# Transposes of the probabilities that move 113 columns of the identity over 113 partitions, not 128, in a fused convolution and window-attention kernel

## The chip, the cores and the metric

The kernel runs on the 8 cores of one Trainium2 chip. Each core computes 4 of the 32 images and exchanges nothing with the others. The time is that of the device, in microseconds, for the slowest core; it is the median of several executions. The profile shows one execution on the slowest core.

## The reference, cut to what matters

The input is `x`, 32 images of 56 x 56 positions with 128 channels, in float32. First comes a depthwise 3 x 3 convolution, then one block of shifted-window attention with an MLP:

```python
x = depthwise_conv3x3(x, kernel with its centre set to 0) + x
y = layernorm(x) * norm1_w + norm1_b
y = roll(y, (-3, -3)); win = y cut into 8 x 8 windows of 7 x 7 positions   # N = 49 tokens
q, k, v = win @ qkv_w.T                                                # 8 heads of 16
attn = softmax(q @ k.T * 16**-0.5 + bias[head] + shift_mask[window])   # 49 x 49
out = (attn @ v) @ proj_w.T + proj_b, windows put back, rolled back
x = x + out
z = layernorm(x) * norm2_w + norm2_b
x = x + gelu(z @ fc1_w.T + fc1_b) @ fc2_w.T + fc2_b                      # hidden 512
```

## The kernel before, in words

The unit of work is a strip: one row of eight windows, 8 x 49 = 392 positions (`TOK`). A core has 4 images of 8 strips, 32 in all (`STRIPS`). Channels lie on the 128 partitions, and positions in the free dimension, except in the scores and the probabilities.

The program gives each engine its own loop, `for t in range(STEPS): step(t)`. Within a step every engine does a fixed list of operations, each for its own strip (`t`, `t - 1`, `t - 2` and so on), so about five strips are in work at once. No planner orders anything: the order on each engine is the written list, and the engines meet only through semaphores. An engine that waits holds up all that is behind it in its list.

What the engines do for one strip:

- SyncE loads x (three copies shifted by a column) and stores the output.
- VectorE does the eight taps of the convolution (`tap_0` to `tap_7`, lines 654 to 661; the last strip of an image takes nine rows of sums instead of seven), `add_table` (line 721: scores plus bias and mask, from PSUM banks 0 to 3 to SBUF), row maxima, row sums, reciprocals (lines 742 and 752), the normalisations and the residuals (line 759: the first, line 770: the output).
- GpSimd (POOL) subtracts the maxima, multiplies by the reciprocals (`probabilities_0` line 360, `probabilities_1` line 365) and makes the low parts of the operands that are split in two (lines 344 and 370).
- ScalarE does squares, logarithms and exponentials of the layernorms, copies out of PSUM, the exponentials of the softmax and the gelus; it loads a table of functions twice a step (lines 536 and 539).
- TensorE does all products. Most are float32, two records each (lines 866 and 870, 943 to 951, 991 to 1002); those of `q`, `k` and `fc1` are float32r (lines 875 to 883, 956 to 984).

The probabilities of a strip lie in `prob[128, 2, 32, 64]`: on the partitions the queries of two windows, the even window on 0 to 48 and the odd one on 64 to 112; in the free dimension 32 rows (4 groups `g` x 4 window pairs `p` x 2 head parities `e`) of 64 elements, 49 keys and 15 zeros. The product with `v` needs the keys on the partitions. So `transposes(n, g, to)` turns a group: four instructions, each with one pair's 128 columns of `prob` (2 x 64) as weights, with the identity as the moving operand, into a bank of PSUM: keys of the two parities on partitions 0 to 48 and 64 to 112, queries in the columns.

Four groups make 16 transposes a strip, in this order on TensorE: `transposes_0` and `transposes_1` (banks 6 and 7), which wait for `probabilities_0`; `scores` of the next strip; `transposes_2` (bank 4), which waits for `probabilities_1`; and, first in the next step, `transposes_3` (bank 5). Behind it come `fc1_2`, `fc1_0`, `fc1_1`, `fc1_3`, `prob_by_v` and the rest. `fc1_1` (first product at line 964) writes bank 4, so it waits for the copy that empties it.

The copies into `prob_t` are ScalarE's. `copy_prob_t_0` (line 481) waits for `transposes_1` and empties banks 6 and 7; `gelu_set` (line 536) loads the gelu table; `copy_prob_t_1` (line 487) waits for `transposes_3` and empties banks 4 and 5. Both read columns 0 to 48 and 64 to 112 of each 128 (`[:, :, 0:N]` of rows of 64). The list of ScalarE begins, and the wait of `fc1_1` reads:

```python
                on(copy_prob_t_0, t - 5)
                on(gelu_set, t - 6)
                on(copy_prob_t_1, t - 5)
                on(gelu_2, t - 6)
...
            def fc1_1(n):
                after(pe, pt_ready[1], n + 2)
```

Of the kernel before, what the change touches and what calls it, by code (L numbers as in the profile page):

```python
# [20 lines left out]
N = WS * WS  # L21
# [2 lines left out]
FIRST_EDGE = 2  # L24
WARMERS, SPARE, IDLE_BANK = 16, 7, 6
GROUPS = C // 32
HID = 4 * C
HB = HID // C
REL = 2 * WS - 1
# [23 lines left out]
def build(nc, x, columns, pairs, qkv_centre, win_mask, late, rel_rows, out):  # L53
    with ExitStack() as ctx:
        def sb(name, shape, dt=F32):
            return ctx.enter_context(nc.sbuf_tensor(name, shape, dt))
# [7 lines left out]
        qkv_centre_sb = sb("qkv_centre_sb", [C, 3 * C + C])  # L64
        late_sb = sb("late_sb", [C, C + 2 * HID + C])
        wmask = sb("wmask", [C, 2, PAIRS, N])

        def column(name, n=0):
            return columns_sb[:, AT[name].start + n:AT[name].start + n + 1]

        qkv_raw, centre = qkv_centre_sb[:, 0:3 * C], qkv_centre_sb[:, 3 * C:]
        wproj, fc1_raw = late_sb[:, 0:C], late_sb[:, C:C + HID]
        wfc2 = late_sb[:, C + HID:C + 2 * HID].rearrange("p (n c) -> p n c", n=HB)
        ident = late_sb[:, C + 2 * HID:]
        ln1_w, ln1_b, ln2_w, ln2_b = column("norm1_w"), column("norm1_b"), column("norm2_w"), column("norm2_b")
# [8 lines left out]
        wqk_r = sb("wqk_r", [C, 2, 2 * C], F32R)  # L84
        wfc1 = sb("wfc1", [C, HID])
        wfc1_r = sb("wfc1_r", [C, 2, HID], F32R)
# [15 lines left out]
        bias_q = sb("bias_q", [C, N, HEADS])  # L102
        table = sb("table", [C, 2, GROUPS, PAIRS * 2 * N])

# [9 lines left out]
        q = sb("q", [C, 2, TOK + 64 - N])  # L114
        k = sb("k", [C, 2, PER, 2, N])
        v = sb("v", [C, VS, PER, C])
        soft = sb("soft", [C, SOFTS, GROUPS, PAIRS * 2 * N])
        neg_max = sb("neg_max", [C, GROUPS * PAIRS * 2])
        den = sb("den", [C, GROUPS * PAIRS * 2])
        inv_den = sb("inv_den", [C, GROUPS * PAIRS * 2])  # L120
        prob = sb("prob", [C, 2, GROUPS * PAIRS * 2, 64])
        prob_t = sb("prob_t", [C, GROUPS, PAIRS, 2, N])
# [678 lines left out]
        def _(pe):  # L801
# [10 lines left out]
            for n in range(2):  # L812
                ins = pe.matmul(ps_s[:, 0, n * 256:n * 256 + REL * REL], w1_sb[:, n * C:(n + 1) * C], feat[:, 0, :],
                                start=True, stop=True)
# [3 lines left out]
            for n in range(3):  # L818
                ins = pe.matmul(ps_s[:, 2, n:n + 1], qkv_raw[:, n * C:(n + 1) * C], ln1_b, start=True, stop=True)
            ins.then_inc(bias_mm, 1)  # L820
            pe.wait_ge(hidden_ready, 1)
            for r, (r0, r1) in enumerate(((0, C), (C, REL * REL))):
                for n in range(2):
                    ins = pe.matmul(ps_s[0:r1 - r0, 1, r * HEADS:(r + 1) * HEADS], hidden[:, n, r0:r1], w2_sb[:, n, :],
                                    start=n == 0, stop=n == 1)
# [28 lines left out]
            def transposes(n, g, to):  # L854

                for p in range(PAIRS):
                    m = (g * PAIRS + p) * 2
                    ins = pe.transpose(to[:, p * 128:(p + 1) * 128],  # L858
                                       prob[:, n % 2, m:m + 2, :].rearrange("q e k -> q (e k)"), ident)
                return ins  # L860

            def centre_1(n):
# [43 lines left out]
            def transposes_0(n):  # L906
                if n == 0:
                    pe.wait_ge(set_consts, 3)
                    pe.wait_ge(biases_ready, 1)
                pe.wait_ge(prob_ready[0], n + 1)  # L910
                after(pe, lnv2_ready, n)
                transposes(n, 0, ps_all[:, BANK["transposes_0"] + 0, :]).then_inc(pt_mm[0], 1)

            def transposes_1(n):
                if n == 0:
                    pe.wait_ge(set_consts, 3)
                    pe.wait_ge(biases_ready, 1)
                transposes(n, 1, ps_all[:, BANK["transposes_0"] + 1, :]).then_inc(pt_mm[1], 1)

            def transposes_2(n):  # L920
                if n == 0:
                    pe.wait_ge(set_consts, 3)
                    pe.wait_ge(biases_ready, 1)
                pe.wait_ge(prob_ready[1], n + 1)
                after(pe, y_ready, n + 3)
                after(pe, out_ready, n - 1)
                transposes(n, 2, ps_all[:, BANK["transposes_1"] + 0, :]).then_inc(pt_mm[2], 1)
# [165 lines left out]
```

## Time and profile before

| | |
|---|---|
| median of 3 runs | 513.84 us (513.61 to 514.02) |
| the profiled execution | 513.9 us, span of the slowest core 512.1 us |
| spans of the 8 cores | 510.1 to 512.1 us |
| mean granted TensorE clock, slowest core | 0.983 |
| TensorE products busy | 488.2 us (95%), 6916 records |
| TensorE weight loads busy | 364.0 us (71%) |
| VectorE busy | 462.8 us (90%) |
| ScalarE busy | 456.7 us (89%) |
| GpSimd busy | 312.6 us (61%) |
| transposes, line 858 | 512 records, 69.1 us busy |

Busy times of one engine are sums of its records. TensorE's products overlap each other: a record lasts from its start until its result is written, and the next one starts before that, so the distance between starts, not the duration, is what a product costs in a stream. `PEld` is the weight load, which runs ahead of its product and beside the one before. `<-` names what ended an idle time.

### The profile page before, as it was taken

The numbers are of one execution on the slowest core, as the hardware profiler recorded it, in microseconds if no ns is written. First come the engines' busy times: TensorE is split into PE (matmuls) and PEld (weight loads), VectorE is DVE, ScalarE is ACT, GpSimd is POOL, SyncE is SP. The second block draws the span as 40 slices with busy tenths as digits, with TensorE's granted clock in tenths as the row PEclk, the third lists the DMA queues.
The fourth block names the chain that finished last, engine by engine and source line by source line (L and its number), as shares of the span: only waits on it lengthen the run. The fifth ranks groups of instructions, "written<-read, shape, count | busy, mean of one in ns | idle before, by whom it ended". The sixth has DMA issues, their size and how long they took to land.

```text
span 512.1 us, 15883 instructions; the slowest of 8 cores (510.1 to 512.1 us)
## 1 busy us (share of the span) xinstructions
PE 488.2 (95%) x6916; PEld 364.0 (71%) x6916; DVE 462.8 (90%) x679; ACT 456.7 (89%) x750; POOL 312.6 (61%) x208
## 2 busy tenths in 40 slices
PE   7875899999999999999999999999999999999886
PEld 6763577777777777777777777777777777777653
DVE  6878999999999999999999999999999999986621
ACT  3325899999999999999999999999999999999974
POOL 4117777777666766677666766677666766665530
PEclk9697999999999999999999999999999999999999
DMA  7331122222112222222112222222112220000000
GB/s 186 95 127 62 62 75 79 79 77 78 49 48 79 79 77 76 79 79 77 50 46 78 79 81 73 79 77 79 53 43 78 79 85 7 19 19 18 18 17 31
DMA packets 18692, 34.21 MB, mean 67 GB/s; under 512 B 1803, under 2 KB 16830, under 8 KB 18622
## 3 DMA queue, kind: packets, MB, share of 16 engines
q1 hardware_dynamic: 18622, 33.19, 19.6%
q8 instruction: 55, 0.90, 0.7%
q14 instruction: 15, 0.12, 0.1%
HBM read 26.68 MB, written 6.43 MB: 65 GB/s over the span
## 4 chain that ended last, share of the span: by engine, by line
PE 76%; DVE 15%; issue 3%; POOL 3%; DMA 1%; ACT 1%; POOLq 0%; SPq 0%; ACTq 0%; DVEq 0%
PE ps_all L858 10%; PE ps_all L891 5%; PE ps_all L848 5%; PE ps_all L943 4%; PE ps_all L937 4%; DVE acc L657 4%; PE ps_all L870 4%; PE ps_all L866 4%; PE ps_all L991 4%; PE ps_all L947 3%; PE ps_all L951 3%; PE ps_all L1002 3%; PE ps_all L995 3%; PE ps_all L998 3%; DVE soft L721 2%
## 5 line engine op out<-in xcount | busy, mean ns | idle before, releaser
L657 DVE SCALAR_TENSOR_TENSOR acc<-x_in,columns_sb,acc 128x392 f32<-128x392 f32 (+1 forms) x192 | 134.6, 701 | 1.6
L360 POOL TENSOR_TENSOR prob<-soft,inv_den 128x784 f32<-128x784 f32 x32 | 56.7, 1770 | 75.0 <-DVE inv_den L742 75.0
L344 POOL TENSOR_TENSOR y_r<-y,y_r 128x392 fp32r<-128x392 f32 x32 | 34.0, 1062 | 76.8 <-ACT y_r L446 76.8
L858 PE MATMUL ps_all<-late_sb,prob 128*128 128x128 f32 x512 | 69.1, 279 | 2.4 <-POOL prob L360 1.1
L858 PEld LDWEIGHTS ps_all<-late_sb,prob 128*128 128x128 f32 x512 | 57.7, 142 | 19.2 <-issue 6.6
L365 POOL TENSOR_TENSOR prob<-soft,inv_den 128x784 f32<-128x784 f32 x32 | 55.4, 1731 | 13.8 <-DVE inv_den L752 13.8
L348 POOL TENSOR_TENSOR soft<-soft,neg_max 128x784 f32<-128x784 f32 x32 | 58.0, 1811 | 7.6 <-DVE neg_max L726 7.6
L721 DVE TENSOR_TENSOR soft<-ps_all,table 128x1568 f32<-128x1568 f32 x32 | 57.2, 1789 | 4.4 <-PE ps_all L848 2.3
L353 POOL TENSOR_TENSOR soft<-soft,neg_max 128x784 f32<-128x784 f32 x32 | 57.9, 1808 | 0.0
L370 POOL TENSOR_TENSOR z_r<-z,z_r 128x392 fp32r<-128x392 f32 x32 | 42.1, 1317 | 10.7 <-ACT z_r L509 10.7
L539 ACT ACT_TABLE_LOAD x32 | 41.1, 1283 | 0.6
L536 ACT ACT_TABLE_LOAD x32 | 41.1, 1283 | 0.6
L654 DVE SCALAR_TENSOR_TENSOR acc<-x_in,columns_sb 128x392 f32<-128x392 f32 (+1 forms) x32 | 37.4, 1170 | 0.7 <-DMA x_in<-in_x 0.7
L891 PE MATMUL ps_all<-wv,y 128*49 128x64 f32 x1024 | 35.3, 221 | 0.0
L870 PE MATMUL ps_all<-sq,mean_w 128*128 128x392 f32 x64 | 28.2, 524 | 6.3 <-ACT sq L434 6.3
L848 PE MATMUL ps_all<-k,q 32*49 32x98 f32 (+1 forms) x2048 | 33.6, 255 | 0.4 <-ACT k L459 0.4
L481 ACT ACTIVATE prob_t<-ps_all 128x784 f32<-128x784 f32 x32 | 26.4, 825 | 7.0 <-PE ps_all L858 7.0
L737 DVE TENSOR_REDUCE den<-soft 128x16 f32<-128x784 f32 x32 | 31.0, 970 | 1.5 <-ACT soft L471 0.6
L891 PEld LDWEIGHTS ps_all<-wv,y 128*49 128x49 f32 x1024 | 30.6, 124 | 2.4 <-issue 0.2
L759 DVE SCALAR_TENSOR_TENSOR x<-ps_all,b_proj,x 128x392 f32<-128x392 f32 x32 | 20.0, 624 | 13.5 <-PE ps_all L943 13.4
L747 DVE TENSOR_REDUCE den<-soft 128x16 f32<-128x784 f32 x32 | 30.8, 963 | 1.2 <-ACT soft L477 1.2
L937 PEld LDWEIGHTS ps_all<-prob_t,v 128*32 128x32 f32 x2048 | 25.1, 110 | 9.2 <-issue 8.0
(147 smaller groups left out, 1335.7 us busy)
## 6 DMA issues: line engine op xcount, KB each, us to landing
x_in<-in_x SPq DMA_DIRECT2D x28, 756.0 KB, 5.4
out_y<-y_out SPq DMA_DIRECT2D x32, 196.0 KB, 1.9
x_in<-in_x SPq DMA_DIRECT2D x4, 924.0 KB, 6.3
late_sb<-in_late SPq DMA_DIRECT2D x1, 640.0 KB, 5.8
qkv_centre_sb<-in_qkv_centre SPq DMA_DIRECT2D x1, 256.0 KB, 7.3
wmask<-in_win_mask SPq DMA_DIRECT2D x1, 196.0 KB, 11.1
bias_q<-rel_rows SPq DMA_DIRECT2D x7, 10.7 KB
bias_q<-bias_q SPq DMA_DIRECT2D x1, 75.0 KB
```

Source lines behind the costliest of these rows:

```text
L348: pool.tensor_tensor(half_of_soft(n, 0), half_of_soft(n, 0), per_row(neg_max, 0), ALU.add)\
L353: pool.tensor_tensor(half_of_soft(n, 1), half_of_soft(n, 1), per_row(neg_max, 1), ALU.add)\
L360: pool.tensor_tensor(prob[:, n % 2, 0 * ROWS_H:1 * ROWS_H, 0:N], half_of_soft(n, 0), per_row(inv_den, 0), ALU.mult).then_inc(prob_ready[0], 1)
L365: pool.tensor_tensor(prob[:, n % 2, 1 * ROWS_H:2 * ROWS_H, 0:N], half_of_soft(n, 1), per_row(inv_den, 1), ALU.mult).then_inc(prob_ready[1], 1)
L370: pool.tensor_tensor(z_r[:, 1, :], z[:], z_r[:, 0, :].bitcast(F32), ALU.subtract).then_inc(z_lo, 1)
L657: return dve.scalar_tensor_tensor(out=sums, in0=src(dy, dx), scalar=scale, in1=sums, op0=ALU.mult, op1=ALU.add)
L721: dve.tensor_tensor(soft[:, n % SOFTS, :, :], all_scores(), table[:, int(n % PER == PER - 1), :, :], ALU.add).then_inc(biased, 1)
L848: ins = pe.matmul(ps_s[64 * e:64 * e + queries, g, p * 2 * N:(p + 1) * 2 * N], q[at, n % 2, w * N:w * N + queries], k[at, n % 2, w, :, :]. ...
L858: ins = pe.transpose(to[:, p * 128:(p + 1) * 128], prob[:, n % 2, m:m + 2, :].rearrange("q e k -> q (e k)"), ident)
L870: pe.matmul(ps("variance_1"), mean_w[:], sq1[:], start=True, stop=True).then_inc(var1_mm, 1)
L891: ins = pe.matmul(bank("product_v")[64 * h:64 * h + N, w * 64:(w + 1) * 64], y[:, w * N:(w + 1) * N], wv[:, h, :], start=True, stop=True)
L937: ins = pe.matmul(bank("prob_by_v")[32 * g:32 * g + 32, w * N:(w + 1) * N], v[:, n % VS, w, 32 * g:32 * g + 32], prob_t[:, g, w // 2, w % ...
```

## The change

A constant is added, `QUERIES = 64 + N = 113`. Each transpose takes its weights from partitions 0 to 112 of `prob` only, moves the first 113 columns (and partitions) of the identity, and writes columns 0 to 112 of its 128 in the bank. The weights keep their 128 columns. The number of instructions, their order, every wait, and the copies that follow stay as they were. Columns 113 to 127 are no longer written, and nothing reads them.

```diff
@@ -24,6 +24,7 @@
 WARMERS, SPARE, IDLE_BANK = 16, 7, 6
 GROUPS = C // 32
+QUERIES = 64 + N
 HID = 4 * C
@@ -855,8 +856,9 @@
                 for p in range(PAIRS):
                     m = (g * PAIRS + p) * 2
-                    ins = pe.transpose(to[:, p * 128:(p + 1) * 128],
-                                       prob[:, n % 2, m:m + 2, :].rearrange("q e k -> q (e k)"), ident)
+                    ins = pe.transpose(to[:, p * 128:p * 128 + QUERIES],
+                                       prob[0:QUERIES, n % 2, m:m + 2, :].rearrange("q e k -> q (e k)"),
+                                       ident[0:QUERIES, 0:QUERIES])
                 return ins
```

## Rows read from the trace of the kernel before

**Rows 1.** Busy time by stretch, eight strips: engines, clock, DMA share, GB/s.

```profile
219.10:334.16 115.06, 114.93 (x1697) 85.93 (x1697) 113.08 (x162) 112.25 (x186) 75.97 (x48) 1.00 0.21 71
```

**Rows 2.** Waits, 249.9 to 264.24 us: total, times, longest.

```profile
PEld ps_all L964 <- ACT prob_t L487: 0.3, 1, 0.3
PEld ps_all L870 <- ACT sq L434: 0.3, 1, 0.3
```

**Rows 3.** Timeline of TensorE's products: start, us, what.

```profile
247.97 1.04 PE L858 MATMUL ps_all<-late_sb,prob 128*128 128x128 f32 x8
...
249.90 1.09 PE L858 MATMUL ps_all<-late_sb,prob 128*128 128x128 f32 x8
...
251.54 0.34 PE L957 MATMUL ps_all<-z_r,wfc_r 128*128 128x392 f32 x1
251.72 0.34 PE L958 MATMUL ps_all<-z_r,wfc_r 128*128 128x392 f32 x1
```

**Rows 4.** Timeline of TensorE's weight loads, same strip (the first: up to 249.96).

```profile
249.90 0.20 PEld L858 LDWEIGHTS ps_all<-late_sb,prob 128*128 128x128 f32 x2
...
251.01 0.19 PEld L976 LDWEIGHTS ps_all<-z_r,wfc_r 128*128 128x128 f32 x1
...
252.06 0.19 PEld L964 LDWEIGHTS ps_all<-z_r,wfc_r 128*128 128x128 f32 x1 [0.33 <-ACT prob_t L487]
252.17 0.19 PEld L965 LDWEIGHTS ps_all<-z_r,wfc_r 128*128 128x128 f32 x1
```

**Rows 5.** Timeline of ScalarE, same strip.

```profile
249.04 0.82 ACT L481 ACTIVATE prob_t<-ps_all 128x784 f32<-128x784 f32 x1 [0.19 <-PE ps_all L858]
249.89 1.28 ACT L536 ACT_TABLE_LOAD   x1
251.18 0.83 ACT L487 ACTIVATE prob_t<-ps_all 128x784 f32<-128x784 f32 x1
```

**Rows 6.** Waits over the whole run.

```profile
PEld ps_all L964 <- ACT prob_t L487: 8.4, 26, 0.5
```

**Rows 7.** Timelines of TensorE and POOL, a strip with more convolution rows.

```profile
219.10 1.04 PE L858 MATMUL ps_all<-late_sb,prob 128*128 128x128 f32 x8
...
221.23 1.09 PE L858 MATMUL ps_all<-late_sb,prob 128*128 128x128 f32 x8
...
219.32 1.85 POOL L365 TENSOR_TENSOR prob<-soft,inv_den 128x784 f32<-128x784 f32 x1 [0.35 <-DVE inv_den L752]
```

**Rows 8.** Single lines: ns minimum/median/maximum, first and last start; last, groups by shape.

```profile
L858 PEld LDWEIGHTS ps_all<-late_sb,prob x512: 137/140/230, 46.1 to 492.3; 128*128 128x128 f32 x171
L858 PE MATMUL ps_all<-late_sb,prob x512: 272/273/448, 46.1 to 492.4; 128*128 128x128 f32 x171
...
L1002 PE MATMUL ps_all<-gelu,late_sb x64: 492/492/493, 74.6 to 508.6; 128*128 128x392 f32 x64
...
L848 PEld LDWEIGHTS ps_all<-k,q x2048: 115/118/203, 29.2 to 478.7; 32*49 32x49 f32 x181, 32*64 32x64 f32 x6
L848 PE MATMUL ps_all<-k,q x2048: 242/243/397, 29.2 to 478.8; 32*49 32x98 f32 x181, 32*64 32x98 f32 x6
...
L891 PEld LDWEIGHTS ps_all<-wv,y 128*49 128x49 f32 x1024 | 30.6, 124 | 2.4 <-issue 0.2
```

**Rows 9.** The chain that ended last, first strip.

```profile
46.14 1.94 PE ps_all L858 x8
```

**Rows 10.** Timelines of VectorE and POOL, the strip of rows 3.

```profile
249.19 0.74 DVE L657 SCALAR_TENSOR_TENSOR acc<-x_in,columns_sb,acc 128x392 f32<-128x392 f32 x1
250.01 1.79 DVE L721 TENSOR_TENSOR soft<-ps_all,table 128x1568 f32<-128x1568 f32 x1
251.72 0.62 DVE L661 SCALAR_TENSOR_TENSOR x<-x_in,columns_sb,acc 128x392 f32<-128x392 f32 x1
...
249.46 1.34 POOL L370 TENSOR_TENSOR z_r<-z,z_r 128x392 fp32r<-128x392 f32 x1
```

**Rows 11.** Timeline of ScalarE, last strip.

```profile
490.91 0.82 ACT L481 ACTIVATE prob_t<-ps_all 128x784 f32<-128x784 f32 x1 [0.53 <-PE ps_all L858]
```

## The prediction

> **What bounds the kernel now.** I read a stretch of whole strips first, from the first transposes of one strip to those of the strip eight later, 219.10 to 334.16 us: eight strips in 115.06 us (14.38 each), TensorE busy 114.93 us, VectorE 113.08, ScalarE 112.25, the granted clock 1.00 [rows 1]. Three engines are nearly full, so TensorE's own sum does not decide alone: the places where it waits for another engine do.
>
> The waits of one plain strip come second. TensorE's longest waits for another engine are two loads of 0.3 us [rows 2]. The one at L870 lies beside a running product: the view has no wait of the product itself, so it costs nothing. The other, at L964 (first product of `fc1_1`), waits for the copy L487 on ScalarE, and there the products stop too. In TensorE's timeline the f32r products follow each other 0.18 us apart (251.54, 251.72) [rows 3]; the next one would be due at 251.90, but its load starts only at 252.06 [rows 4], after L487's end (251.18 + 0.83 = 252.01) [rows 5]. That load also lies open: the next load comes 0.11 us on [rows 4]. TensorE loses some 0.16 + 0.11 = 0.27 us. On ScalarE, L481 starts at 249.04, 0.03 us after the end of `transposes_0` and `transposes_1` (247.97 + 1.04 = 249.01) [rows 3], having idled 0.19 us for them; behind it stand the table load L536 of 1.28 us and L487, with no gap that matters [rows 5]. Over the run L964 waits for L487 in 26 of the 32 strips, 8.4 us in all [rows 6].
>
> That gives the ring that sets the period: end of `transposes_1`, L481, table load, L487, L964, all of TensorE's later work up to L1002, `transposes_0` and `transposes_1`. `scores`, `transposes_2`, `transposes_3`, `fc1_2` and `fc1_0` lie between the end of `transposes_1` and L964, beside ScalarE's 3 us, with about 0.27 us to spare. The first two groups of transposes are in the ring, the last two are not.
>
> Every eighth strip differs. It has more convolution rows, so VectorE's chain is longer: there `transposes_2` starts at 221.23, 1.09 us after the end of the eight before it (219.10 + 1.04 = 220.14) [rows 7], where a plain strip has 0.89 (249.01 to 249.90) [rows 3]. It is 0.20 us late, because POOL's L365 ends only at 219.32 + 1.85 = 221.17 [rows 7]. In such a strip the ring is not the bound.
>
> **The change, part by part.** 16 transposes a strip, 512 in all, keep their weights (128 columns of `prob`, now from 113 partitions) and move 113 columns of the identity instead of 128. Nothing is added, no wait moves, and the copies L481 and L487 read the same elements (0 to 48 and 64 to 112 of each 128).
>
> *One transpose.* Eight take 1.04 us [rows 3] and one of them 273 ns [rows 8], so they start (1.04 - 0.273)/7 = 0.1096 us apart. Are those the moving columns? A record with 392 columns takes 492 ns and one with 128 columns 273: 219/264 = 0.83 ns a column; 98 columns take 243 where that line gives 248 [rows 8]. 128 x 0.83 = 106.7 ns is nearly the whole spacing. At the lower clock of the first strip the eight take 1.94 us [rows 9], so the spacing scales with TensorE's clock. A transpose thus moves a column in 0.83 ns, and 15 fewer save 12.5 ns. No row shows 113 partitions, or a transpose with fewer columns. Bounds: nothing saved (row of 128 columns), and 30 ns if it fell to the 98-column row; I take 12.5, since the 113 lies by the 128-column row and on the line. Below nothing is the slower rival's case.
>
> The Trainium skill (TensorE: Matmul & The Clock Gate, "Back-to-back issue gap") gives a column one cycle, N/2.4 + 2.5 ns, so 56 ns for 128 columns; the measured spacing of 110 ns is two cycles a column, and the measurement decides. By that rule a transpose would save 6.25 ns and the sum below would halve, to about 512.4 us.
>
> *In the ring.* `transposes_0` and `transposes_1`: 8 x 12.5 = 0.100 us a strip, all on the path. It counts at full length, since the last one's own duration shortens too.
>
> *Beside the ring.* `transposes_2` and `transposes_3`: 0.100 us off TensorE's work, 0 off the time. What hides it is the copy chain on ScalarE: L487 begins after the table load (251.17), and `transposes_3` is done before (249.90 + 1.09 = 250.99) [rows 3, 5]. L964 will simply be reached 0.1 us earlier and wait 0.1 us longer. If that cover were gone, these would be worth the same 0.1 us again.
>
> *What is late next.* With a period 0.1 us shorter, counted from the end of `transposes_1`: VectorE's L721 starts at 250.01, 0.08 us after its predecessor's end (249.93), while items that run on overlap by 0.08 (251.80 and 251.72), so 0.16 us of slack become 0.06 [rows 10]. ScalarE idles 0.19 us before L481 and keeps half [rows 5]. POOL's L370 ends at 250.80 [rows 10] and L976's load starts at 251.01 [rows 4]; it will be due 0.2 us sooner, and may wait by hundredths, ahead of L964, where there is room. None of these turns into the bound.
>
> *Strips with VectorE as the bound.* `transposes_1` of that strip ends 0.1 us earlier, but `transposes_2` waits for POOL's L365, which hangs on VectorE's chain since the strip before, and starts where it did. These four strips (one in eight) save nothing.
>
> *The ends.* The first strip's eight run at the lower clock, 1.94 us, and are on the chain that ended last: 0.2 us there [rows 9]. In the last strip L481 starts at 490.91 after idling 0.53 us for the transposes, and the rest follows in the same way: 0.1 us [rows 11].
>
> *Sum.* 32 strips less 4 leave 28, of which 27 at 0.100 and the first at 0.2: 2.9 us. The profiled execution took 513.9 us (span 512.1 and 1.8 around it), so 511.0; the median of the runs shown is 513.84, which gives 510.9. I predict **511.0 us**.
>
> **Rivals.**
>
> *The whole gain.* If L964 did not hang on L487, all 16 transposes would count: 32 x 0.2 = 6.4 us, 507.4. Against it: L964 starts 0.05 us after L487's end, in 26 strips [rows 4 to 6]. 6%.
>
> *VectorE takes over earlier.* Its 0.16 us in front of L721 shrink to 0.06; should one or two more strips after each long one lose their gain, 8 to 10 of the 28 go and about 1.9 us stay: 512.0. For it: VectorE is busy 113.08 of 115.06 us [rows 1]. Against it: L964's wait is missing in 6 strips only [rows 6], no more than the four long ones, the first and the last. 8%.
>
> *The weight load paces the transposes.* It keeps its 128 columns. Ordinary loads from 128 partitions take 0.19 us for 128 columns [rows 4] and 124 ns for 49 [rows 8]: 0.84 ns a column, so 107 ns for 128, level with the spacing of 110. If it paces them, fewer moving columns bring nothing: 513.8. Against it: the loads of transposes take 140 ns, not 190 [rows 8], and where one lies open, behind the scores, two of them are over after 0.20 us, so the second starts 0.06 us after the first, while behind the open load of L964 the next comes 0.11 us after [rows 4]. The load thus needs about 0.06 of the 0.11 us. 14%, with whatever else would hide the gain wholly.
> The Trainium skill (same page, "LDWEIGHTS (loading the stationary operand)") says that a load costs its columns over 1.2 GHz, whatever the contraction size: 107 ns for 128. By that rule the spacing would stay and the time would be 513.8; the open loads of the f32r products agree with it, those of the transposes at 0.06 us do not.
>
> *Slower: 113 partitions lose the short load.* The 140 ns loads are seen only with 128 partitions. If a load from 113 took the ordinary way (190 ns), transposes could stand as the f32r products do, 0.18 us apart [rows 3]: 0.07 more each, 0.55 us in the ring and 0.55 beside it, less the 0.27 to spare there: 0.83 us x 32 = 27 us, 540. It decides as soon as the spacing exceeds 0.110 us, and at 0.115 it would already cost 28 x 8 x 0.005 = 1.1 us. For it: 113 is no count that any row shows. Against it: 49-column loads take 118 ns from 32 partitions and 124 from 128 [rows 8], so fewer partitions have not made a load longer. 6%.
>
> **From cases to numbers.** The forecast has 66%; with it go 8% and 6% of smaller and larger gains; 14% none, 6% slower. A difference of 0.2% (about 1.0 us) is what a measurement tells from no change. Faster by more: 0.80; within: 0.14; slower: 0.06. The forecast's own range is 510.2 (the four long strips gain too, and 0.4 us of difference between executions) to 511.9. The range given reaches over the smaller gain to no change, 514.0; it leaves out the whole gain and the slower case, 12% in all.
>
> **What would show it.** Right: eight transposes in 0.94 us instead of 1.04, both pairs of groups; the period of the plain strips 14.25 us instead of 14.35; L964 still 0.05 us behind L487 and its wait grown by 0.1 us (8.4 to about 11 us in all); the two strip periods around a long one 14.36 and 14.52 (the second unchanged); VectorE's L721 with less idling ahead; the load records of L858 still near 140 ns. Wrong: groups of 1.04 us (the load paces them) or longer; loads of 190 ns; a period 0.2 us shorter (the copy did not bind); L964 without a wait; or groups of 0.94 us with the period unchanged, which would mean that a ring through VectorE or POOL had been level with this one.

## The result, and the profile after

The changed kernel took 512.38 us (median of 9 runs), the kernel before 513.84 (9 runs); the ratio is 0.9970, 95% interval 0.9960 to 0.9981. So it is faster, by 1.5 us (0.3%), half of the 2.9 us that the sum gave. 511.0 was predicted. The time lies inside the stated range, but 0.5 us above the end of the forecast's own (511.9). One of the nine, and a few of the executions below, ran in a slower state (534.92 us here), which the ratios and the counts of cores leave out.

The spans of the eight cores hold the reason. The view of the cores, changed kernel:

```profile
core 3: 509.0 us, clock 0.983
core 4: 508.3 us, clock 0.983
core 5: 508.8 us, clock 0.983
core 6: 510.8 us, clock 0.977
core 7: 510.0 us, clock 0.977
```

Before, core 3 took 512.1 us at the same 0.983; it was the slowest core there. Over all executions, the cores at a mean clock of 0.983 or more have a median span of 511.3 us before and 508.8 after: where the clock is the same, the change is worth about 2.5 us. The two cores with the least clock, 7 and 6, take 1.1 and 1.9 us longer than the median of the other six (508.9), and the slowest core is the time.

**The strips.** Core 3 after, timeline of TensorE, two plain strips (start, duration, what):

```profile
246.44 0.94 PE L859 MATMUL ps_all<-late_sb,prob 113*128 113x113 f32 x8
...
248.28 0.99 PE L859 MATMUL ps_all<-late_sb,prob 113*128 113x113 f32 x8
...
250.01 0.34 PE L960 MATMUL ps_all<-z_r,wfc_r 128*128 128x392 f32 x1
...
260.70 0.26 PE L859 MATMUL ps_all<-late_sb,prob 113*128 113x113 f32 x1
```

and the load that waits for the copy (timeline of the weight loads), then ScalarE's timeline with the copy and what comes before it:

```profile
250.43 0.19 PEld L966 LDWEIGHTS ps_all<-z_r,wfc_r 128*128 128x128 f32 x1 [0.42 <-ACT prob_t L488]
```

```profile
247.42 0.82 ACT L482 ACTIVATE prob_t<-ps_all 128x784 f32<-128x784 f32 x1
248.26 1.28 ACT L537 ACT_TABLE_LOAD   x1
249.56 0.83 ACT L488 ACTIVATE prob_t<-ps_all 128x784 f32<-128x784 f32 x1
```

Eight transposes take 0.94 us where they took 1.04, and 0.99 behind the scores where they took 1.09 [rows 3]. The period is 260.70 - 246.44 = 14.26 us, 14.35 before. L488 ends at 250.39 and the load (L966 now, L964 before) starts 0.04 to 0.05 us later, as before [rows 4, 5]; it idled 0.33 us and now idles 0.42. The chain that ended last (core 6, start, duration, what) now goes by these very steps; before, over the same stretch of core 3, it went by TensorE's products alone:

```profile
248.99 0.30 PE ps_all L859 x3
249.29 0.02 issue
249.31 0.82 ACT prob_t L482
250.14 0.02 issue
250.15 1.28 ACT L537
251.44 0.01 issue
251.45 0.84 ACT prob_t L488
252.28 0.04 issue
252.33 0.44 PE ps_all L966
```

The durations of the changed line (ns minimum/median/maximum, first and last start), then the wait over the whole run, core 3:

```profile
L859 PEld LDWEIGHTS ps_all<-late_sb,prob x512: 138/140/231, 45.6 to 489.2; 113*128 113x128 f32 x171
L859 PE MATMUL ps_all<-late_sb,prob x512: 257/260/447, 45.7 to 489.3; 113*128 113x113 f32 x171
```

```profile
PEld ps_all L966 <- ACT prob_t L488: 10.6, 26, 0.5
```

A transpose takes 260 ns (273 before), its load 140 as before [rows 8]; starts lie (0.94 - 0.26)/7 = 0.097 us apart, some 12.5 ns less. The wait grew from 8.4 to 10.6 us over the same 26 strips [rows 6].

A strip with more convolution rows, core 3, TensorE:

```profile
217.66 0.94 PE L859 MATMUL ps_all<-late_sb,prob 113*128 113x113 f32 x8
...
219.79 0.99 PE L859 MATMUL ps_all<-late_sb,prob 113*128 113x113 f32 x8 [0.23 <-POOL prob L366]
...
232.19 0.26 PE L859 MATMUL ps_all<-late_sb,prob 113*128 113x113 f32 x1
```

From `transposes_0` to `transposes_2` it is 2.13 us here as it was before (219.10 to 221.23, [rows 7]): the saving is waited away, and the wait is now visible. This strip's period is 14.53 us, before 14.52. The first transpose eight strips later starts at 332.04, so eight strips take 114.38 us; before, 115.06 [rows 1]: 0.68 us less, where seven strips of 0.10 were expected.

**The start.** The stretch from 49 to 56 us after, cores 3 and 6 (span, busy times of PE, PEld, DVE, ACT and POOL, granted clock, DMA share, GB/s):

```profile
49.00:56.00 7.00, 5.71 (x114) 4.51 (x115) 6.92 (x9) 4.87 (x7) 4.54 (x3) 0.97 0.37 112
...
49.00:56.00 7.00, 6.09 (x123) 5.13 (x107) 6.37 (x7) 3.77 (x6) 3.73 (x3) 0.52 0.33 113
```

Core 6, at 0.52, runs nearly all of this stretch at the low one of the two levels. What that costs, products of the first strips, core 3 and then core 6:

```profile
45.65 1.74 PE L859 MATMUL ps_all<-late_sb,prob 113*128 113x113 f32 x8 [0.34 <-POOL prob L361]
48.84 1.26 PE L859 MATMUL ps_all<-late_sb,prob 113*128 113x113 f32 x8
51.87 1.10 PE L893 MATMUL ps_all<-wv,y 128*49 128x64 f32 x32
60.23 0.99 PE L859 MATMUL ps_all<-late_sb,prob 113*128 113x113 f32 x8 [0.81 <-POOL prob L361]
...
45.96 1.74 PE L859 MATMUL ps_all<-late_sb,prob 113*128 113x113 f32 x8 [0.33 <-POOL prob L361]
49.15 1.77 PE L859 MATMUL ps_all<-late_sb,prob 113*128 113x113 f32 x8
53.29 1.95 PE L893 MATMUL ps_all<-wv,y 128*49 128x64 f32 x32
62.11 0.99 PE L859 MATMUL ps_all<-late_sb,prob 113*128 113x113 f32 x8 [0.80 <-POOL prob L361]
```

The two cores are 0.31 us apart at the first strip's transposes and 1.88 us at the second's, so 1.57 us are lost between; later they lose nothing more. Before, core 3's first eight took 1.94 us [rows 9], so those too ran at the low level; but in the stretch 49 to 56 us no core of that execution was under 0.94. In the changed one cores 6 and 7 are (0.52 and 0.58).

The list of cores over all executions makes this a count. A core at a mean clock of 0.977 or less over the whole span, as cores 6 and 7 are here, is taken as one that kept the low level longer:

```
kernel                                  executions  cores <= 0.977   median span of cores >= 0.983
before (beside runs 1 to 4)                 21         8 of 168              511.3
before (beside runs 5 to 8)                 13         0 of 104              511.3
changed                                      8        16 of  64              508.8
```

In 6 of the changed kernel's 8 executions such a core is the slowest. The 16 have a median span of 510.05 us, 1.25 more than the cores at 0.983 or more. The limit is a choice, and some cores lie between; at 0.980 or less there are 34 of 64 in the changed kernel, and 26 of 168 and 8 of 104 in the one before.

### The profile page after: what moved, and what is told of

It reads as the page before. It is cut to its first block, busy times and chain, and to the rows that moved or that the text cites. A ratio compares the mean times of both kernels' runs of the same rounds, so it can differ in the third digit from the quotient of the medians.

```text
span 510.8 us, 15883 instructions; the slowest of 8 cores (508.3 to 510.8 us)
## 1 busy us (share of the span) xinstructions
PE 484.7 (95%) x6916; PEld 360.7 (71%) x6916; DVE 463.4 (91%) x679; ACT 456.7 (89%) x750; POOL 312.7 (61%) x208
## 4 chain that ended last, share of the span: by engine, by line
PE 60%; DVE 16%; ACT 14%; POOL 4%; issue 4%; DMA 1%; POOLq 0%; SPq 0%; DVEq 0%; ACTq 0%
PE ps_all L893 5%; ACT L537 5%; DVE acc L658 5%; PE ps_all L939 4%; PE ps_all L945 4%; PE ps_all L859 4%; PE ps_all L872 4%; PE ps_all L868 4%; ACT prob_t L488 3%; PE ps_all L993 3%; PE ps_all L949 3%; PE ps_all L953 3%; PE ps_all L1004 3%; ACT prob_t L482 3%; PE ps_all L997 3%
## 5 line engine op out<-in xcount | busy, mean ns | idle before, releaser
L859 PEld LDWEIGHTS ps_all<-late_sb,prob 113*128 113x128 f32 x512 | 53.4, 143 | 19.9 <-issue 6.7
L859 PE MATMUL ps_all<-late_sb,prob 113*128 113x113 f32 x512 | 63.4, 268 | 3.1 <-POOL prob L366 1.8
L722 DVE TENSOR_TENSOR soft<-ps_all,table 128x1568 f32<-128x1568 f32 x32 | 57.3, 1789 | 1.9 <-PE ps_all L849 1.8
L371 POOL TENSOR_TENSOR z_r<-z,z_r 128x392 fp32r<-128x392 f32 x32 | 42.3, 1322 | 10.6 <-ACT z_r L510 10.6
L472 ACT ACTIVATE soft<-soft 128x784 f32<-128x784 f32 x32 | 27.0, 845 | 4.7 <-POOL soft L349 4.7
```

The lines of the kernel that those rows point to most:

```text
L371: pool.tensor_tensor(z_r[:, 1, :], z[:], z_r[:, 0, :].bitcast(F32), ALU.subtract).then_inc(z_lo, 1)
L722: dve.tensor_tensor(soft[:, n % SOFTS, :, :], all_scores(), table[:, int(n % PER == PER - 1), :, :], ALU.add).then_inc(biased, 1)
L859: ins = pe.transpose(to[:, p * 128:p * 128 + QUERIES], prob[0:QUERIES, n % 2, m:m + 2, :].rearrange("q e k -> q (e k)"), ident[0:QUERIES, ...
```

## The experiments

Each ran beside the kernel before, on the same chip, and is compared with it; the kernel before took 514.34, 514.05 and 514.06 us in the three sets. Where an edit says `width`, the call is

```diff
-ins = pe.transpose(to[:, p * 128:p * 128 + QUERIES], prob[0:QUERIES, ...], ident[0:QUERIES, 0:QUERIES])
+width = ...
+ins = pe.transpose(to[:, p * 128:p * 128 + width], prob[0:width, ...], ident[0:width, 0:width])
```

**First strip wide.** `width = QUERIES if n > 0 else C`

> The change in all strips but the first, whose 16 transposes stay at 128 columns and partitions. Theory A (the first strip's shorter transposes let the low clock last longer on some core, and that core sets the time): every core has a mean granted clock of 0.983 or more, spans 508.9 to 509.4 us on the slowest core, time 511.1 us (the first strip's 0.1 to 0.2 us is given back), 1.2 us below the changed kernel's 512.4. Rival B (the clock's late rise has nothing to do with the first strip's transposes): some cores still at 0.977 to 0.980, time 512.4. Rival C (the plain strips give less than 0.1 us each on most cores): 512.4 with all clocks at 0.983.

Measured 511.78 us against 514.34, ratio 0.9940 (0.9922 to 0.9958): 2.6 us less, where the whole change gave 1.5. No core of 40 is at 0.977 or less, and 6 of 40 are at 0.980 or less, the share that the kernel before has beside it. Theory B falls, and A holds in the main. Its "every core at 0.983 or more" does not: in the profile core 5 has 0.62 in the stretch 49 to 56 us, a mean clock of 0.980, and is the slowest, 510.0 us:

```profile
49.00:56.00 7.00, 6.08 (x109) 5.21 (x108) 5.16 (x7) 4.45 (x7) 4.39 (x3) 0.62 0.37 114
```

**First strip narrow alone.** `width = QUERIES if n == 0 else C`

> Only the first strip's 16 transposes move 113 columns; the other 31 strips are as before. Theory A: some core keeps the low clock for longer in most executions and ends about 1.5 us later: 515.2 us against 513.8, slower than before. Rival B: 513.7 (0.1 to 0.2 us gained in the first strip).

Measured 515.21 against 514.34, ratio 1.0009 (0.9997 to 1.0020): 0.9 us more by the medians, 0.5 by the ratio, not told from no change by the interval. A's 1.4 us is not reached, and B's gain is not there. The count is plain: 26 of 80 cores are at 0.977 or less, against 8 of 168 for the kernel before beside it; in 7 of its 10 executions such a core is the slowest, before in 2 of 21. Core 5, the slowest (513.7 us), in the same stretch:

```profile
49.00:56.00 7.00, 6.08 (x126) 5.04 (x111) 6.50 (x7) 3.64 (x6) 3.59 (x3) 0.51 0.38 116
```

So 16 shorter transposes out of 512 bring the longer low clock by themselves.

**Ring groups alone, and the others alone.** `width = QUERIES if n > 0 and g < 2 else C`, and `... g >= 2 ...`

> Strips 1 to 31: only transposes_0 and transposes_1 at 113; transposes_2 and transposes_3 and the first strip at 128. The ring through the copy on ScalarE says that these two groups carry the whole gain: same time as the kernel with only the first strip wide, 511.1 us. Rival (all 16 transposes count alike): half of the gain, 512.5.

> Strips 1 to 31: only transposes_2 and transposes_3 at 113; transposes_0 and transposes_1 and the first strip at 128. The ring says no gain: 513.8 us, and the wait of fc1_1 grows by 0.1 us a strip (8.4 to about 11 us). Rival (all 16 count alike): 512.5.

`transposes_0` and `transposes_1` alone: 511.54 against 514.34, ratio 0.9941 (0.9924 to 0.9958), 2.8 us less. `transposes_2` and `transposes_3` alone: 514.29, ratio 0.9997 (0.9986 to 1.0008), nothing. One strip of TensorE's timeline and then the run's wait of `fc1_1`, for the ring groups alone:

```profile
261.66 0.94 PE L860 MATMUL ps_all<-late_sb,prob 113*128 113x113 f32 x8
263.49 1.09 PE L860 MATMUL ps_all<-late_sb,prob 128*128 128x128 f32 x8
```

```profile
PEld ps_all L967 <- ACT prob_t L488: 8.2, 26, 0.4
```

and for the others alone:

```profile
262.12 1.04 PE L860 MATMUL ps_all<-late_sb,prob 128*128 128x128 f32 x8
264.05 0.99 PE L860 MATMUL ps_all<-late_sb,prob 113*128 113x113 f32 x8
```

```profile
PEld ps_all L967 <- ACT prob_t L488: 10.6, 26, 0.6
```

Both kernels take the same 0.1 us a strip off TensorE. In the first it shows in the time and the wait stays (8.4 before); in the second the wait takes all of it. This is the ring as predicted, and the rival that all 16 count alike falls. Both have the first strip wide, and none of their 144 cores is at 0.977 or less.

**Half-width transposes beside the ring.** `width = C if n == 0 else 64 if g >= 2 else QUERIES`. This kernel leaves out the odd windows' part of `transposes_2` and `transposes_3`.

> First strip at 128; from then on transposes_0 and transposes_1 at 113, transposes_2 and transposes_3 at only 64 columns and partitions (the odd windows' part of these two groups is left out of the computation). That takes 8 x 41 ns = 0.33 us more off TensorE's work beside the ring. The ring says none of it shows: level with the kernel with only the first strip wide, 2.6 to 2.8 us below the kernel before. Rival (TensorE's work counts): 31 x 0.33 = 10 us less than that.

Measured 511.75 against 514.05, ratio 0.9953 (0.9938 to 0.9968): 2.3 us less, level with the first strip wide alone. The eight transposes behind the scores took 0.71 us, and the wait grew again:

```profile
262.12 0.71 PE L860 MATMUL ps_all<-late_sb,prob 64*128 64x64 f32 x8
```

```profile
PEld ps_all L967 <- ACT prob_t L488: 12.0, 26, 0.6
```

That is 0.28 us less than the 0.99 of 113 columns, and it buys no time: the rival that TensorE's work counts (10 us less) falls. The wait of `fc1_1` took little of it, 12.0 us in all against 10.6 with the first strip wide alone, 0.05 us a strip. The rest went into gaps ahead of it: the first load behind the transposes, L976, starts 0.64 us after the first of them, and 0.73 with 113 columns. Why no sooner was not taken apart.

**Idle products at the start.** In the kernel before and in the changed one:

```diff
             def variance_1(n):
+                if n == 2:
+                    warm(18)
                 pe.wait_ge(sq1_ready, n + 1)
```

> The kernel before with 18 more idle products (36 records of 128 columns, some 3.9 us) on TensorE where it waits for L434 at 40 to 44 us, so that it does not stand still before the first strip. Theory A (the low clock before and in the first strip follows that standstill, and costs the transposes and scores there): no low clock after 41 us, mean clock 0.99 or more, first strip's eight transposes in 1.04 instead of 1.94 us, some 1.5 us gained: 1.5 us below the kernel before. Rival: clock or not, the first strips wait for VectorE and POOL: no gain.

> The changed kernel (all 32 strips at 113) with the same 18 idle products. Theory A: with the clock high in the first strip its shorter transposes do no harm: same clock on all cores, and the difference to the kernel before with the same idle products is the ring's, 28 x 0.1 = 2.8 us. Rival B (something else in the changed first strip costs the 1 us): only 1.5 to 2 us below that one.

Kernel before with them: 512.76 against 514.05, ratio 0.9976 (0.9967 to 0.9986), 1.3 us less. Changed kernel with them: 511.22, ratio 0.9946 (0.9934 to 0.9958), 2.8 us less, so 1.5 us below the other, where A said 2.8. The low level from about 41 us is gone on all cores of both; the first strip's eight transposes, kernel before with idle products, core 5:

```profile
46.27 1.06 PE L858 MATMUL ps_all<-late_sb,prob 128*128 128x128 f32 x8 [1.09 <-POOL prob L360]
```

1.06 instead of 1.94 us, but the wait ahead of them grew from 0.33 (kernel before, core 3) to 1.09. By the time alone rival B would have won. The spans say otherwise. Over all executions the median core takes 509.95 us in the kernel before and 506.95 in the changed one, 3.0 less. But the changed one has cores at 506.0 us (0, 2) and at 509.2, 508.5 and 508.3 (3, 1, 4), and these three have a new low stretch, in the second strip. Cores 0 and 3, 59 to 64 us:

```profile
59.00:64.00 5.00, 4.86 (x121) 3.91 (x108) 5.00 (x6) 4.93 (x9) 4.51 (x5) 1.00 0.09 15
...
59.00:64.00 5.00, 4.72 (x84) 4.18 (x85) 4.41 (x7) 4.00 (x7) 4.46 (x4) 0.66 0.00 0
```

I had taken the clock as settled once the first standstill was filled; there are two more, of 0.8 us each, before the second strip's transposes. They alone do not bring it: the kernel before with the same idle products has the same two (0.78 and 0.81 us on core 3), and a clock of 1.00 from 59 to 64 us on all 8 cores of its profiled execution.

**Both together.** First strip wide and 18 idle products.

> First strip at 128, the other strips at 113, and the 18 idle products. Theory A: level with the changed kernel with idle products, within 0.2 us, since with the clock high the first strip's width matters only by 0.1 us.

Measured 511.15 against 514.05, ratio 0.9948 (0.9935 to 0.9960): level with the changed kernel with idle products, as expected, and with the same flaw: cores 5 and 6 have 0.66 from 59 to 64 us and spans of 508.8 and 508.6, the others 1.00 and 505.9 to 507.7. So the second low stretch does not hang on the first strip's width.

**More idle products.** In the changed kernel and in the one before:

```diff
             def variance_1(n):
+                if n in (2, 3):
+                    warm(18 if n == 2 else 3)
                 pe.wait_ge(sq1_ready, n + 1)
...
             def transposes_0(n):
+                if n in (0, 1):
+                    warm(4)
                 pe.wait_ge(prob_ready[0], n + 1)
```

> The changed kernel with 18 idle products before L434's wait, 3 more before the same wait one strip later, and 4 each before the first products of transposes_0 in strips 0 and 1. Theory A (low clock after 41 us comes from TensorE's standstills among the first strips): no low clock after 25 us on any core, spans 506 to 507 us on all of them instead of 506.0 to 509.2, time 508.8 us, some 5 us below the kernel before. Rival: the second low stretch stays on some cores, 511.2 as with the 18 alone.

> The kernel before with the same idle products. With the clock high after the start in both, the two differ by the ring's gain alone: this one 2.8 us (28 strips x 0.1) above the changed kernel with the same products. Rival (the missing 1.4 us of the change lies in the plain strips): 1.5 us.

Changed: 509.90 against 514.06, ratio 0.9923 (0.9911 to 0.9936), 4.2 us less and the fastest kernel of the study; the changed one, beside the kernel before on its own chip, gave 1.5. Before: 512.55, ratio 0.9964 (0.9952 to 0.9976). They differ by 2.65 us by the medians and by 2.1 by the two ratios, whose intervals are wide enough to leave the rival's 1.5 us possible. The single cores tell more: their median over all executions is 509.8 us before (40 cores) and 507.3 after (48), 2.5 apart, close to the ring's 2.8. The plain strips' period of 14.24 to 14.26 us speaks against the rival too. Every core of both has full clock in the stretch where it was lost (core 0 of the changed one here), and the spans lie together:

```profile
40.00:65.00 25.00, 23.03 (x422) 18.35 (x423) 24.35 (x34) 21.00 (x36) 19.59 (x14) 1.00 0.13 37
```

```profile
core 0: 506.6 us, clock 0.990
...
core 7: 507.9 us, clock 0.989
```

The time is 1.1 us above the 508.8 expected: the spans are 506.6 to 507.9, not 506 to 507. Part of it may be the idle products themselves, which stand ahead of the transposes; that was not taken apart.

## Why the prediction was right or wrong

**The ring: right.** Its place (L964 behind L487), its members and what lies beside it are borne out three ways: the two groups in it alone give 2.8 us, the two beside it nothing, and 0.28 us more off those again nothing.

**One transpose, 12.5 ns: right.** 273 to 260 ns, spacing 0.110 to 0.097 us, at the low level 1.94 to 1.74 us for eight. That is 0.83 ns for each of the 15 columns, two cycles at 2.4 GHz. The Trainium skill (TensorE: Matmul & The Clock Gate, "Back-to-back issue gap") gives one cycle a column; the trace does not agree, since the saving is 12.5 ns and not 6.25. That the measured total came near half of the sum is no support for the smaller figure: each plain strip gave the full 0.10.

**The load as the pace: fell.** The loads stayed at 140 ns, and the spacing fell to 0.097 us with their 128 columns unchanged. By the Trainium skill (TensorE: Matmul & The Clock Gate, "LDWEIGHTS (loading the stationary operand)") a load of 128 columns takes 107 ns; the trace does not agree for these loads. Nor did 113 partitions lengthen the load: the slower rival's first step did not happen.

**Strips with VectorE as the bound: right.** Same period (14.53 and 14.52 us), the saving turned into a wait of `transposes_2`. Eight strips gave 0.68 us for 0.7. From the second strip's transposes to the last's, core 3 took 429.07 us before (60.77 to 489.84) and 426.58 after (60.23 to 486.81): 2.5 us, for 2.6 in the sum's terms.

**VectorE takes over earlier: did not happen.** The slack ahead of L721 shrank as said (it is L722 now and starts at 248.38, where its predecessor ends at 248.39), and the plain strips still gained: their period is 14.24 to 14.26 us on core 3, as forecast.

**The ends: wrong, and as far as the runs show this is the miss.** The step read that the first strip's eight run at the lower clock and booked 0.2 us gained for it. That gain came (1.94 to 1.74 us). But the step took the clock of the trace of before as given, whatever TensorE does until it rises (about 49 us there). With the shorter transposes 16 of 64 cores kept the low level into the next strip, at 1.57 us in the profiled pair and 1.25 by the medians, and one such core of eight is enough. The sum without it, 511.0, is near what the cores with the clock of before show: the slowest of them takes 509.1 us (median over the executions), and with 1.8 around the span that is 510.9; they are 30 of 64, so the slowest of eight such cores would take a little longer. With the late cores it is 512.4. No rival held a loss at the start, so no chance was given to it; "0.4 us of difference between executions" was the only allowance.

What is shown: the 16 transposes of the first strip bring it. Alone they raise the count of such cores to 26 of 80; with them wide, none of 216 cores is such a one in the four kernels that have the first strip wide and no idle products. With TensorE kept occupied until the second strip the low stretch is gone, and the two kernels differ by 2.65 us, the median cores by 2.5. What is open: why some cores keep the level and others, with the same program, don't, and what in the shorter transposes tips it. The cores differ in when their first strip starts, by tenths of a microsecond; that this decides was not tried.

## What to carry to other kernels

Cut an instruction's work where it lies in the ring that sets the period, and expect nothing for the same cut beside it: here half of the 16 transposes carried the whole gain. Find the ring by the wait that stands in nearly every period with the same small distance to its releaser, and follow that releaser back until the chain closes.

A shorter instruction near a change of TensorE's clock is not only shorter. When several cores must all be done, count the mean clock of every core over many executions before trusting one core's start-up; with the standstills of the start filled by idle products the change gave 2.65 us here (2.5 on the median core), without them 1.5.

## What the runs showed of the hardware

A float32 transpose moves one column in 0.83 ns at the high level of the clock, and its 128-column load takes 140 ns, from 128 and from 113 partitions alike, against 190 ns for the f32r products' loads. With 64 columns eight took 0.71 us behind the scores and one 0.229 us (mean), so by estimate they start (0.71 - 0.23)/7 = 0.07 us apart, more than the 0.053 of 64 columns; what paces them there was not tried.

The granted clock reacted to small differences in TensorE's work: in the first strip 15 of 128 columns less in 16 instructions, with the same instructions in the same order, raised the cores with a longer low stretch from 8 of 168 to 26 of 80. Filling the standstill at 40 to 44 us removed the low stretch there on all cores. With the transposes of the later strips at 113 columns a new one then appeared at 59 to 63 us, on 3 of 8 cores (first strip at 113) and 2 of 8 (first strip at 128); with all of them at 128, and standstills of the same 0.8 us ahead, on none of 8.
